# Attention inside an expert layer: where the softmax denominators are summed, and how the value products are grouped

**Profiler page.** The page is one execution under the profiler, slowest core; times in us unless marked ns, Lnnn a source line. Parts: engine busy times, 40 slices in busy tenths (PEclk is TensorE's granted clock), DMA queues, the critical chain, the costliest instruction groups (busy, mean ns, idle before and its releaser), DMA issues.

```text
span 4359.0 us, 59984 instructions; the slowest of 8 cores (4346.4 to 4359.0 us)
## 1 busy us (share of the span) xinstructions
PE 4268.0 (98%) x20754; PEld 1827.2 (42%) x20754; DVE 1657.9 (38%) x2200; ACT 1608.9 (37%) x2152; POOL 456.3 (10%) x868
## 2 busy tenths in 40 slices
PE   7999999999999999999999999999999999999998
PEld 3444444444444444444444434344444444444443
DVE  4343443332534423323444353532435323323334
ACT  2324444333244433333322244443333333333332
POOL 2110101001011011011011101011010110011010
PEclk9999999999999999999999999999999999999999
DMA  9554444445654344344485434344345443344343
GB/s 174 89 89 60 71 60 72 67 63 81 129 97 88 62 71 71 61 71 73 93 155 99 84 58 73 56 66 76 65 87 127 65 77 66 63 71 75 63 71 97
DMA packets 146478, 352.71 MB, mean 81 GB/s; under 512 B 17416, under 2 KB 17544, under 8 KB 144656
## 3 DMA queue, kind: packets, MB, share of 16 engines
q0 software_dynamic: 121856, 297.92, 42.9%
q1 hardware_dynamic: 23472, 50.87, 3.7%
q10 hardware_dynamic: 864, 0.09, 0.0%
HBM read 629.90 MB, written 16.78 MB: 148 GB/s over the span
## 4 chain that ended last, share of the span: by engine, by line
PE 88%; issue 5%; DVE 4%; DMA 2%; DVEq 0%; POOL 0%; ACT 0%; SPq 0%; POOLq 0%; ACTq 0%
PE pA L482 39%; PE pB L594 35%; PE pA L526 3%; PE pV L558 3%; PE pS L542 2%; DVE acc L891 2%; DMA ows<-ow 1%; PE pS L452 1%; PE pA L542 1%; PE pV L452 1%; DVE y L945 1%; PE pB L576 1%; DVE hl L898 1%; PE pS L422 1%; PE pS L428 1%
## 5 line engine op out<-in xcount | busy, mean ns | idle before, releaser
L594 PE MATMUL pB<-W,h 128*128 128x512 bf16 x8192 | 1854.0, 379 | 3.5 <-DVE y L941 2.2
L482 PE MATMUL pA<-xn,W 128*128 128x512 bf16 x8192 | 1798.7, 379 | 3.6 <-ACT xn L654 2.9
L945 DVE TENSOR_TENSOR y<-pB,y 128x512 f32<-128x512 f32 x960 | 658.2, 689 | 2250.0 <-PE pB L594 2249.5
L688 ACT ACTIVATE h<-pA,b1s 128x512 bf16<-128x512 f32 x1024 | 705.7, 689 | 1462.9 <-PE pA L482 1462.9
L594 PEld LDWEIGHTS pB<-W,h 128*128 128x128 bf16 x8192 | 769.9, 98 | 1034.9 <-issue 166.3
L482 PEld LDWEIGHTS pA<-xn,W 128*128 128x128 bf16 x8192 | 782.1, 98 | 944.1 <-issue 16.6
L891 DVE TENSOR_TENSOR acc<-acc,X 128x1024 f32<-128x1024 f32 x384 | 468.7, 1221 | 20.6 <-DVE acc L891 0.9
L730 ACT ACTIVATE X<-pS 128x1024 bf16<-128x1024 f32 x256 | 261.9, 1023 | 556.0 <-PE pS L544 535.4
L293 POOL DMA_DIRECT2D W<-w x512 | 271.5, 530 | 1560.7 <-PE pA L482 1519.4
L299 POOL DMA_DIRECT2D W<-w x256 | 135.3, 533 | 2132.9 <-PE pB L594 2132.5
L730 ACT ACTIVATE X<-pA 128x1024 bf16<-128x1024 f32 x256 | 261.1, 1020 | 0.0
(11 more groups left out here) (116 smaller groups left out, 1573.7 us busy)
## 6 DMA issues: line engine op xcount, KB each, us to landing
W<-w POOLq DMA_DIRECT2D x512, 256.0 KB, 4.2
W<-w POOLq DMA_DIRECT2D x256, 512.0 KB, 7.1
xt<-x SPq DMA_DIRECT2D x64, 256.0 KB, 4.0
out<-og SPq DMA_DIRECT2D x64, 256.0 KB, 2.7
xt<-x SPq DMA_DIRECT2D x24, 512.0 KB, 4.7
qws<-qw POOLq DMA_DIRECT2D x32, 256.0 KB, 4.3
ows<-ow POOLq DMA_DIRECT2D x7, 1024.0 KB, 11.5
y<-x SPq DMA_DIRECT2D x8, 512.0 KB, 11.4
```

The lines of the kernel that those rows point to most:

```text
L482: mm = e.matmul(A[i % 2], W1[:, u, cc, :], xn[half][:, cc, ts * 512:(ts + 1) * 512], start=(cc == 0), stop=(cc == 7))
L594: mm = e.matmul(B[r % 2], h[:, u, t * 128:(t + 1) * 128], W2[:, dh, u, :], start=(u == 0), stop=(u == 7))
L688: e.activation(out=h[:, u, ts * 512:(ts + 1) * 512], in_=A[i % 2], func=AF.Gelu, bias=b1[:, uh * 8 + u, e_i:e_i + 1]).then_inc(s_h, 1)
L945: e.tensor_tensor(out=y[:, dh, t, :], in0=B[RG[gc, i] % 2], in1=y[:, dh, t, :], op=ALU.add).then_inc(s_y, 1)
```

**Timings so far.**

- time, median of 3: 4365.15 us (4362.9 to 4365.2)
- profiled execution: 4360.94 us, span 4359.0 us
- TensorE matmuls: 4268.0 us busy, 98% of the span
- VectorE: 1657.9 us, 38%
- ScalarE: 1608.9 us, 37%
- granted TensorE clock, all cores: 0.997 to 0.999
- one L594 matmul: 379 ns

**Task.**

```
xn  = layernorm(x)                                  # 16 x 2048 x 1024
q   = xn @ q_w.T + q_b                              # 16 heads of 64
k,v = strided_conv(xn) @ {k_w,v_w}.T + {k_b,v_b}    # 1024 keys
att = softmax(q @ k.T * scale)                      # per head, 2048 x 1024
s   = (att @ v) @ out_w.T + out_b
h   = gelu(xn @ w1[e] + b1[e]);  yf = h @ w2[e] + b2[e]   # for all 8 experts
g   = silu((sum over e of yf) * norm_g)
out = x + s * g
```

**Change tried.** The denominator product of the only job of a chunk, and of the second of two, goes to the value bank (pV0 or pV1) that its job doesn't use; only the first of two jobs keeps a turn in the ring. The exponents get four slots: the two of X and two in og, the tile in which outputs are staged at the ends of passes. The value products of four key blocks run together, in every second visit. Waits are added for the new uses of the banks and of og.

```diff
--- before.py
+++ after.py
@@ -64,10 +64,7 @@
         for i in range(16):
             rg[g, i] = len(user)
             user.append(("y", 16 * g + i + 1))
-            if i == 0 and g in DEFER:
-                rd[DEFER[g]] = len(user)
-                user.append(("den", DEFER[g]))
-            if i == 10 and NJOB[g]:
+            if i == 10 and NJOB[g] == 2:
                 rd[JB[g]] = len(user)
                 user.append(("den", JB[g]))
     return rg, rd, user
@@ -177,6 +174,8 @@
         cacc = [acc[:, 0:512], acc[:, 512:1024]]
         RB = hl.bitcast(F32)[:, 0, :]
         PV = [pV0, pV1]
+        ogb = og.bitcast(BF16)
+        XS = [X[:, 0, :], X[:, 1, :], ogb[:, 0, :], ogb[:, 1, :]]
         yflat = y.rearrange("p a b c -> p (a b c)")
         xtw = [xt[:, 2 * s:2 * s + 2, :].rearrange("p a b -> p (a b)") for s in range(2)]
         XT = [xntm[:, :], ao[:, 7, :]]
@@ -239,6 +238,9 @@
 
         def kvno(b, kt, i):
             return (b * 2 + kt) * 16 + i
+
+        def den_bank(n):
+            return B[RD[n] % 2] if n in RD else PV[(n + 1) % 2][:, :]
 
         @block.sync
         def _(e):
@@ -551,14 +553,16 @@
                     if kc == 0:
                         if n >= 2:
                             e.wait_ge(s_ao, n - 1)
+                        if n >= 1 and n - 1 not in RD:
+                            e.wait_ge(s_rb, 2 * n - 1)
                         e.wait_ge(s_v, 16 * (b + 1))
                     for d in range(2):
                         e.wait_ge(s_ex, 2 * bt + d + 1)
                         st, sp_ = kc + d == 0, kc + d == 7
                         e.matmul(pv[0:64, :], vp[:, kc + d, pr * 128:pr * 128 + 64],
-                                 X[:, d, 0:512], start=st, stop=sp_)
+                                 XS[2 * (bt % 2) + d][:, 0:512], start=st, stop=sp_)
                         e.matmul(pv[64:128, :], vp[:, kc + d, pr * 128 + 64:pr * 128 + 128],
-                                 X[:, d, 512:1024], start=st, stop=sp_).then_inc(s_av, 1)
+                                 XS[2 * (bt % 2) + d][:, 512:1024], start=st, stop=sp_).then_inc(s_av, 1)
 
                 def ring_free(r):
                     if r >= 2:
@@ -569,13 +573,16 @@
                             e.wait_ge(s_rb, 2 * v + 1)
 
                 def denominators(n):
-                    r = RD[n]
-                    ring_free(r)
+                    if n in RD:
+                        ring_free(RD[n])
+                    elif n >= 1:
+                        e.wait_ge(s_ao, n)
+                    pd = den_bank(n)
                     e.wait_ge(s_sum, 9 * (n + 1))
                     for d in range(2):
-                        e.matmul(B[r % 2][0:64, :], ones[:, 0:64], hl[:, d, 0:512],
+                        e.matmul(pd[0:64, :], ones[:, 0:64], hl[:, d, 0:512],
                                  start=(d == 0), stop=(d == 1))
-                        mm = e.matmul(B[r % 2][64:128, :], ones[:, 0:64], hl[:, d, 512:1024],
+                        mm = e.matmul(pd[64:128, :], ones[:, 0:64], hl[:, d, 512:1024],
                                       start=(d == 0), stop=(d == 1))
                     mm.then_inc(s_den, 1)
 
@@ -603,7 +610,8 @@
                             e.wait_ge(s_gv, 10 * p + 1)
                         if i % 2 == 0:
                             bt = b0 + i // 2
-                            if b0 < bt <= b1_:
+                            if b0 < bt <= b1_ and (bt - b0) % 2 == 0:
+                                values(bt - 2)
                                 values(bt - 1)
                             if bt < b1_:
                                 scores(bt)
@@ -626,6 +634,7 @@
                             e.wait_ge(s_ex, 8 * JB[gc])
                         o_group(p, 0, i - 8)
                 if nj == 2:
+                    values(b1_ - 2)
                     values(b1_ - 1)
             for t in range(8):
                 o_group(NPASS - 1, 1, t)
@@ -710,7 +719,7 @@
                                  bias=qb[:, (n % 16) // 2:(n % 16) // 2 + 1]).then_inc(s_q, 1)
                 def inverse(n):
                     e.wait_ge(s_den, n + 1)
-                    e.activation(out=RB, in_=B[RD[n] % 2], func=AF.Ln).then_inc(s_rb, 1)
+                    e.activation(out=RB, in_=den_bank(n), func=AF.Ln).then_inc(s_rb, 1)
                     e.wait_ge(s_rb, 2 * n + 1)
                     e.activation(out=RB, in_=RB, func=AF.Exp, scale=-1.0).then_inc(s_rb, 1)
 
@@ -722,12 +731,15 @@
                     if k == k0 + 10:
                         inverse(n - 1)
                     e.wait_ge(s_sc, k + 1)
-                    if k >= 2:
-                        e.wait_ge(s_av, k - 1)
-                        e.wait_ge(s_sum, 9 * n + max(1, kc - 2) if kc >= 2 else 9 * n - 3 + kc)
+                    if k >= 4:
+                        e.wait_ge(s_av, k - 3)
+                        e.wait_ge(s_sum, 9 * n + max(1, kc - 4) if kc >= 4 else 9 * n - 5 + kc)
+                    if c == 0 and k == k0 + 2:
+                        for s in range(2):
+                            e.wait_ge(s_st[s], 16 * 8 * p)
                     if k % 256 == 0:
                         e.wait_ge(s_kv, 32 * (b + 1))
-                    e.activation(out=X[:, k % 2, :], in_=SL[k % 2], func=AF.Exp,
+                    e.activation(out=XS[k % 4], in_=SL[k % 2], func=AF.Exp,
                                  scale=SCALE_ATT).then_inc(s_ex, 1)
                 if nj == 1:
                     inverse(JB[gc])
@@ -882,13 +894,13 @@
                     e.wait_ge(s_ex, 2 * bt + 2)
                     if n > 0:
                         e.wait_ge(s_sum, 9 * n)
-                    e.tensor_tensor(out=acc[:, :], in0=X[:, 0, :], in1=X[:, 1, :],
+                    e.tensor_tensor(out=acc[:, :], in0=XS[0], in1=XS[1],
                                     op=ALU.add).then_inc(s_sum, 1)
                 else:
                     for d in range(2):
                         e.wait_ge(s_ex, 2 * bt + d + 1)
                         e.wait_ge(s_sum, 9 * n + kc + d - 1)
-                        e.tensor_tensor(out=acc[:, :], in0=acc[:, :], in1=X[:, d, :],
+                        e.tensor_tensor(out=acc[:, :], in0=acc[:, :], in1=XS[(kc + d) % 4],
                                         op=ALU.add).then_inc(s_sum, 1)
 
             def split(n):
@@ -963,6 +975,8 @@
                     if kv_l2 and i >= 8:
                         v_evict(b, 1, i)
                     if c == 15 and i >= 8:
+                        if i == 8:
+                            e.wait_ge(s_av, 8 * JB[gc])
                         final(p * 16 + i - 8)
                     if c == 13:
                         g0 = 10 * p
```

**Effect.** The edit saved 1.2% of the run time.

The changed kernel takes 0.9883 of the time before (95% interval 0.9866 to 0.9901): 51 us less, with a base of 4364.8 us.

What follows compares the result with a forecast made beforehand. TensorE, busy in 98% of the span, was taken to set the time. Savings of 31 us (one-job chunks), 6 (two-job chunks) and 10 (fewer changes of matmul kind) summed to 47 of 4365; forecast 4319 us, range 4307 to 4341.

Steps and rivals of the forecast that it cites:

- TensorE's waits and changes of kind are all there is to win: Whole kernel: TensorE, busy 98% of the span, sets the time; only what it waits for or wastes between matmuls can be won.
- the feared fall of the clock to 0.98: TensorE's denser stream is granted 0.98 of its clock instead of 0.998, time about 4395 us; slower was given 0.03.
- The wait of the products in one-job chunks: Denominator products of the 36 one-job chunks: idle bank and two value pairs moved ahead of group 9 remove the wait, about 31 us.
- The size of the wait over all products: Ahead of the denominator products: 1.0 us lost where the profile's wait shows 0.84, so some 42 us in all 50 waits.
- the longer visit hides half the wait of these first products: First product in each of 14 two-job chunks: it keeps its ring bank, the longer visit hides half its wait, 6 us.
- When the split's signal reaches TensorE: At the denominator product: the signal arrives about 3616.1, just as TensorE comes there; y(9) ends some 0.6 us after the split's subtraction.
- Ten us for fewer changes of kind: Value visits: two fewer per job, each sparing one change of about 0.105 us; 13 us at most over 64 jobs, 10 taken.

**Why the prediction was right, and where its terms were off.**

Main cause: TensorE, busy 98% of the span, stood still ahead of the denominator products, 36.4 us in all beyond the bare change of matmul kind, since the product took a PSUM bank of the ring that VectorE freed late: the y addition of group 9, called y(9), came behind the split of the sums. The change removed all of it; most of the rest of the 48 us between the two profiled executions are about 10 us for fewer changes of matmul kind. With the bank move alone the kernel took 4338.3 us instead of 4363.1 (22 us less by the ratio, 24 by the starts of the matmuls), with the grouping alone 4333.0 and 4335.5 (29 us less), with both 51 us less. The times thus nearly add up, though ahead of the products the two parts do overlap (26 us less with the bank alone, 23 with the grouping alone, 36.4 with both): the grouping also spares the changes of kind, and by itself it passes 5 us of delay on to the group behind the product, which both together do not.

- **That TensorE's waits and changes of kind are all there is to win** held. The granted clock of the cores stayed at 0.997 to 0.999, and the waits and distances between matmuls account for the 48 us of span; the feared fall of the clock to 0.98 did not come in the runs that the ratio rests on.
- **The wait of the products in one-job chunks (31 us forecast)** was there: 0.82 us in most of the 36 chunks, 30 us in all, and it went whole.
- **The size of the wait over all products** was wrong. I took 42 us for 50 waits, from one chunk with 1.0 us and a wait of 0.84 in the profile; it was 36.4. (50 times 0.84 is 42, but 50 times 1.0 is 50, and 0.16 more for each on the 32.2 us of the profile is 40: the step from one chunk to all was a guess.) That chunk lost 0.91 us where 0.82 is usual, 0.13 us of its 1.0 belonged to the wait of group 10 for y(8), and the first product of a two-job chunk lost only 0.41 us.
- **That the longer visit hides half the wait of these first products** was wrong for the same reason: it delays TensorE by 0.43 us, and they had 0.41 to lose. All 14 lost nothing afterwards, 6 us. The mistake in the wait and the mistake in the half cancelled: 37 us forecast, 36.4 measured.
- **When the split's signal reaches TensorE** was put too late. I put it 0.6 us ahead of y(9)'s, at just the time when TensorE arrives with both parts. With the bank alone the product started 0.15 us after the split's subtraction had ended, so only 0.11 of the 0.82 us were left to lose; with both parts TensorE came 0.49 us after that end. In the ring the product had started 0.25 us (0.34 in the one chunk that the prediction read) after the end of y(9): the 0.60 us by which the split ends earlier and this 0.10 make up the 0.71 us that the bank took. The bank was worth more and the arrival had more slack than I said.
- **Ten us for fewer changes of kind** were 11.5 around the value and score pairs, of which 1.2 came back at the second pair of the products. A change cost 0.09 to 0.10 us (a value pair behind a group started 0.309 us after the last group matmul instead of 0.216), and one was spared 114 times, not 128: in two-job chunks one value visit had stood right behind the product, which is of the same kind (128 x 64), and cost nothing there before (0.22 us from start to start). "TensorEngine Tiling (Array Packing)" of the Trainium skill says under Key Properties that a change of tiling mode drains TensorE while a change of tile alone does not. The trace agrees: about 0.1 us at each change between 128 x 128, 128 x 64 and 64 x 128, none between two products of one shape.
- **Not forecast:** 2.0 us at the ends of two-job chunks (before, the last value pair started 0.15 us after the exponents that it needed, and the first layer behind it 0.13 us late; now two older blocks come first and neither waits), 1.6 us behind the products, and 2.9 us given back between groups, 2.1 of them by the wait of group 8 told at the end. Together they win 0.7 us: that the sum of 47 came so near to the 48 of the span is in part luck, as misses of 1 to 3 us went both ways.
- **The four slots by themselves** do nothing: with them alone the ratio was 1.0014 (0.9981 to 1.0047) and the products still waited 31.7 us.

That the position of the value pairs matters beside their grouping was shown by a kernel with both parts of the change but only two value pairs after group 8: 4329.7 us, 16 more than with four, and 0.11 us lost again ahead of each product.

**What to carry to other kernels.**

When a short product takes its turn in a busy ring of accumulators, look whether its bank is freed by an engine that has other work queued ahead: an accumulator that is idle just then takes away what that engine adds (here 0.71 of 0.82 us). Work that has to be done anyway can be laid ahead of the wait instead: with the grouping alone, two value pairs (0.43 us) moved in front cut a wait of 0.82 us to 0.37, of which 0.16 were lost again at the group behind. Group matmuls of one tile shape, since each change of shape cost 0.1 us here; and take the size of a wait from all its occurrences, by kind of chunk, before multiplying one of them.

**What the runs showed of the hardware that was not expected.**

- The product in the ring started later behind its releaser than other matmuls did: 0.25 us after the end of the y addition that freed its bank in 41 of 50 cases, 0.34 in the chunk that the prediction read (y(9) ended near 3616.36, the product started at 3616.70). It is not the kind of addition: group 10, held up by y(8) in the same chunk, started at 3613.97, 0.15 us after its end.

```profile
3613.14 0.69 DVE L945 TENSOR_TENSOR y<-pB,y 128x512 f32<-128x512 f32 x1
```

  At the idle bank the product, too, started 0.15 us after the subtraction that it waited for. In the code the product in the ring has a second wait, for the sum, behind the one for its bank, and that one has long been met; in the other two cases the wait that ends last is the last one. Whether this is the 0.1 us was not tried. If it is, some 5 of the 36.4 us (an estimate: 50 times 0.1) were not VectorE's lateness but the order of the waits.
- A visit with few pairs brought a small wait elsewhere. After group 6 the changed kernel has a visit with scores alone, and group 8 then starts 0.14 us late in 49 chunks (the 3.77 us of the sixteen matmuls at 3570.47 against 3.63 of the others), since VectorE has a y addition, two sums of the exponents (2.54 us) and another y addition to do in that time. Before, group 10 lost 0.13 us in 36 chunks in the same way.
- The second of two value pairs in a visit started 0.24 us after the first, the third and fourth 0.22 us after the one before: the cost of a change of kind reaches into the second pair by 0.02 us. The second pair of a product that had waited was not late.
